# Reading a row tile's expert number one step earlier on TensorE, in a graph and mixture-of-experts layer

## The edit

The instruction that reads the expert number of tile t into a register of TensorE moves from between the transposes and the second product to the head of the step, before the first layer of tile t+1. In the last tile, behind the loop, it moves ahead of two semaphore waits. Nothing else changes.

```diff
                 for k in range(4):
                     t = 4 * i + k
+                    ex = pe.value_load(expI[0:1, ds(t, 1)], min_val=0, max_val=X - 1)
                     hidden(t + 1, k + 1)
                     pe.wait_ge(s_ztin[k % 2], 32 * i + 16 * (k // 2 + 2))
                     turn_z(t + 2, k + 2)
-                    ex = pe.value_load(expI[0:1, ds(t, 1)], min_val=0, max_val=X - 1)
                     pe.wait_ge(f_hTe, t + 3)
                     pe.wait_ge(f_yo, t + 1)
                     for c in range(FC):
                         a = pe.matmul(ps_y2[k % 2], hT[k % 2][:, c, :], w2s[:, ds(ex, 1), c, :].rearrange("p o f -> p (o f)"),
                                       start=(c == 0), stop=(c == FC - 1))
                     a.then_inc(f_y, 1)
+            ex = pe.value_load(expI[0:1, FT - 1:FT], min_val=0, max_val=X - 1)
             pe.wait_ge(f_hTe, FT + 2)
             pe.wait_ge(f_yo, FT)
-            ex = pe.value_load(expI[0:1, FT - 1:FT], min_val=0, max_val=X - 1)
```

## The computation

```python
topk_vals, topk_idx = jax.lax.top_k(gate_logits, K)                        # K = 2 of E = 16 experts
topk_w = jax.nn.softmax(topk_vals, axis=-1)
h = jax.nn.relu(jnp.einsum('bsh,ehf->bsef', x, w1) + b1)                   # 256 -> 512
expert_out = jnp.einsum('bsef,efh->bseh', h, w2) + b2                      # 512 -> 256
sel = jnp.take_along_axis(expert_out, topk_idx[:, :, :, None], axis=2)
moe = jnp.sum(topk_w[..., None] * sel, axis=2)
y = x + moe                                                                # then a layer norm
```

## The kernel as it stood

| | |
|---|---|
| time, median of three | 2320.89 us |
| span of the profiled execution | 2504.8 us |
| TensorE busy (matmul, weight load) | 1933.7 us, 1281.9 us |
| VectorE, ScalarE, GpSimd busy | 1523.4, 1094.8, 1365.7 us |
| first layer, line 2101 | 1808 recorded matmuls, 223.5 us |
| second product, line 2121 | 896 recorded matmuls, 223.8 us |
| expert loop in the profile | from about 1925 to 2407 us |
| TensorE in 2040 to 2290 us | 238.02 of 250.00 us busy, granted clock 1.00 |
| the other engines there | VectorE 92.72, ScalarE 115.38, GpSimd 115.88 us; DMA share 0.53 |

### Its profile

The page is one execution under the profiler, slowest core; times in us unless marked ns, Lnnn a source line. Parts: engine busy times, 40 slices in busy tenths (PEclk is TensorE's granted clock), DMA queues, the critical chain, the costliest instruction groups (busy, mean ns, idle before and its releaser), DMA issues.

```text
span 2504.8 us, 43129 instructions
## 1 busy us (share of the span) xinstructions
PE 1933.7 (77%) x11937; PEld 1281.9 (51%) x11938; DVE 1523.4 (61%) x3822; ACT 1094.8 (44%) x3069; POOL 1365.7 (55%) x1265
## 2 busy tenths in 40 slices
PE   5656765788889888788888888887553999999940
PEld 3434542455555554444444434445453888888830
DVE  6988888888888888444444444555343333333348
ACT  4635552333333333445554455444441444444433
POOL 1263444776677766666666666663553455433333
PEclk8768888899999999899999999997555999999975
DMA  8300001222232222233333333346453455555574
GB/s 298 127 29 23 28 28 27 87 88 86 87 90 87 89 88 86 85 97 95 93 95 93 95 99 95 92 93 123 158 184 104 91 95 95 95 95 95 94 201 154
DMA packets 160920, 248.21 MB, mean 99 GB/s; under 512 B 26161, under 2 KB 122803, under 8 KB 160756
## 3 DMA queue, kind: packets, MB, share of 16 engines
q0 software_dynamic: 64496, 144.32, 23.4%
q1 hardware_dynamic: 93300, 99.37, 13.0%
q10 hardware_dynamic: 2960, 2.57, 0.3%
HBM read 182.25 MB, written 63.91 MB: 98 GB/s over the span
## 4 chain that ended last, share of the span: by engine, by line
PE 35%; issue 7%; another core or an unknown queue 7%; ACT 5%; DVE 5%; DMA 1%; ACTq 1%; DVEq 0%; SPq 0%; POOL 0%; POOLq 0%
PE bqk L2121 9%; PE bank L2101 8%; PE b L1852 4%; PE bank L1977 3%; PE bqk L1988 2%; PE b L1866 2%; ACT big L934 2%; ACT big L993 1%; PE bank L2061 1%; PE b L2091 1%; ACT mid L993 1%; PE b L1854 1%; DVE big L1634 1%; DVE st L1160 1%
## 5 line engine op out<-in xcount | busy, mean ns | idle before, releaser
L795 POOL DMA_INDIRECT big<-xn_dram,big x832 | 854.4, 1027 | 426.3 <-issue 220.6
L1852 PE MATMUL b<-big 128*128 128x256 f32 x1468 | 420.7, 414 | 25.2 <-issue 14.9
L1852 PEld LDWEIGHTS b<-big 128*128 128x128 f32 x1468 | 276.1, 203 | 202.6 <-issue 107.4
L1400 DVE TENSOR_TENSOR acc<-acc,b 128x256 f32 x465 | 193.3, 416 | 302.2 <-PE b L1852 152.8
L824 POOL DMA_INDIRECT sum_dram<-mid,idxy x113 | 175.4, 1552 | 279.1 <-ACT mid L1067 218.8
L934 ACT ACTIVATE big<-big 128x128 f32<-128x128 f32 x832 | 265.3, 401 | 41.4 <-DVE big L1376 17.8
L2121 PE MATMUL bqk<-big,mid 128*128 x896 | 223.8, 393 | 25.8 <-issue 24.4
L2101 PEld LDWEIGHTS bank<-late,mid 128*128 128x128 f32 x1808 | 223.3, 195 | 5.9
L2101 PE MATMUL bank<-late,mid 128*128 128x128 f32 x1808 | 223.5, 278 | 0.0
L993 ACT ACTIVATE big<-bank 128x512 f32<-128x512 f32 (+1 forms) x208 | 104.8, 576 | 235.8 <-remote 82.7
L2121 PEld LDWEIGHTS bqk<-big,mid 128*128 128x128 f32 x896 | 162.1, 191 | 65.5 <-issue 46.6
(11 more groups left out here) (336 smaller groups left out, 3493.3 us busy)
## 6 DMA issues: line engine op xcount, KB each, us to landing
big<-w SPq DMA_DIRECT2D x32, 512.0 KB
mid<-z_dram SPq DMA_DIRECT2D x114, 130.0 KB, 2.1
mid<-b SPq DMA_DIRECT2D x113, 128.0 KB
big<-xn_dram,big POOLq DMA_INDIRECT x832
sum_dram<-mid SPq DMA_DIRECT2D x19, 640.0 KB, 13.6
big<-sum_dram SPq DMA_DIRECT2D x18, 640.0 KB, 8.9
acc<-x_pad SPq DMA_DIRECT2D x10, 640.0 KB, 6.8
xn_dram<-big SPq DMA_DIRECT2D x9, 640.0 KB, 3.2
```

The lines of the kernel that those rows point to most:

```text
L795: pool.indirect_dma_start(out=gx[t % GB], out_offset=None, in_=xn_dram, in_offset=bass.IndirectOffsetOnAxis(ap=dstA[:, t:t + 1], axis=0)). ...
L1400: v.tensor_tensor(mine, mine, ps_pair[p % 2][:, C * j:C * (j + 1)], ALU.add).then_inc(s_add, 1)
L1852: a = pe.matmul(ps_pair[p % 2][:, 0:C], wd[t % (2 * EB)], gx[t % GB], start=(j == 0), stop=(j == 1))
```

## On the chip

Change in run time: -1.7%.

The kernel with the read moved takes 2280.97 us (median of four runs, 2279.13 to 2283.11) against 2320.68 us: ratio 0.9832, 95% interval 0.982 to 0.9845, so 39.7 us less. The profiled execution of before was 2504.8 us long, and that of after 2281.3; the surplus lies ahead of the expert loop (it began at 1925 us there and at 1740 us here), so the loops are compared, not the spans. From the first transposes in the loop to the last it is 468.0 us before and 430.4 us after: 37.6 of the 39.7 us.

A forecast was written before the change was run, and what follows sets the result against it. The prediction took TensorE as nearly always at work in the expert loop, with a gap from the value load. Of 45 us of gap 19 would stay, so 2321 - 26 = 2295 us, range 2279 to 2315.

The forecast's parts named there:

- the size of the gap: Ahead of the second product in the expert loop: about 0.4 us a tile, 45 us over 112 tiles.
- The read owns the gap ahead of the second product: On TensorE in the expert loop: the gap belongs to the value load, no other engine causes it; 0.50 us in one tile.
- The gap is the read's time less a lead of two short transposes and a few first-layer matmuls: At the old place: the read takes 0.56 us, the sequencer leads only by two transposes and a few 0.12 us matmuls.
- A lead of 1.1 us behind the second product covers the read: At the new place: queued matmuls of 0.2 us each give a 1.1 us lead, which covers the moved 0.56 us.
- 19 us were to stay as remainders: Gap left after the move: 0.1 us in 84 tiles (8 us), 0.4 us in 28 with the loop's branch (11 us).
- Nothing else should take the place of the gap: In the expert loop: a tile's vector, scalar and DMA work overlaps the gap, so no new wait replaces it.
- Slower by 14 us, since load, branch and waits outlast the lead: At the end of each turn of four: 0.5 us more gap on 28 tiles, 2335 us; chance of slower 0.05.

The follow-up runs named there:

- 2270.5 us: Changed kernel, with VectorE preparing tile t+2's row numbers right behind tile t's sum and SyncE asking for rows ahead of the bias: 2270.5 us, ratio 0.9793.

## Review

### Why the prediction was right, and where its reasoning was not

The forecast was 2295 us, 26 us less than 2321, with a range of 2279 to 2315; measured were 2280.97 us, 39.7 us less. The direction and the range held, but the gain was half as large again as forecast, and the time lies 2 us inside the lower end. That the number held is in part luck: the size of the gap was read off the trace and was right (45 us forecast, 46.6 measured over the loop), while how it was said to arise was wrong, and two other terms were wrong in opposite directions.

**The main cause.** In the expert loop TensorE's sequencer stops ahead of the transposes until their rows have landed, and the read stood behind that stop. So its time lay on a ring of two tiles: landing, read, second product, sum and weight copy on VectorE, row numbers, SyncE's own read, the 2.1 us load, the next landing in that buffer. The ring, not the array (3.73 us a tile), set the pace: 8.50 us for two tiles before, 7.83 after, and 56 x 0.67 = 37.5 us is the gain of the loop; of the ring's parts only that from landing to second product became shorter, from 1.12 to 0.38 us. That it is the ring was shown from three sides. With the read left at its old place, but the row numbers prepared ahead of VectorE's weight copy and the rows asked for ahead of the bias on SyncE, the kernel took 2275.16 us, no slower than with the read moved. With the read between first layer and transposes, just ahead of the stop, it took 2280.13 us. And with a second read on SyncE, which has nothing to do with TensorE's queue, it took 2338.19 us, against 2319.38 without.

**The read owns the gap ahead of the second product.** True as far as it went: with no read in the loop the kernel took 2279.34 us, and the gap's 46.6 us over the loop fell to nothing that the profile lists.

**The gap is the read's time less a lead of two short transposes and a few first-layer matmuls.** Wrong, and this is the step that failed. By that sum the place between first layer and transposes should have gained almost nothing, and it gained all 39 us. The lead there was not the depth of a queue but how early the rows had landed: the sequencer's next instruction started 0.041 us after the landing in all kernels. With two reads at the old place (2356.66 us) they left no gap in a tile whose rows came 1.7 us early, and 1.58 us in one whose rows came 0.2 us early. The Trainium skill (Perfetto Trace Analysis, "Tensor Engine Instruction (MATMUL, LD_WEIGHTS)") has the sequencer go on once it has pushed a matmul into the wait queue, before its semaphores are satisfied. The trace does not show that here: whatever stood behind the transposes, with their wait against a register's value, started only after the landing. Whether it is the register in the wait, or a wait that finds another still open, was not tried.

**A lead of 1.1 us behind the second product covers the read.** Right: the read at the head of the step cost 1.6 us against none at all, and a second read there 11.5 us more, 0.1 us a tile.

**19 us were to stay as remainders, 0.1 us in 84 tiles and 0.4 us in the 28 at a loop end.** This is the term that was mis-sized, by 16.6 us too much. The remainder at the first layer was 2.4 us, loop ends included.

**Nothing else should take the place of the gap.** Wrong, by 8.6 us: the transposes' wait for rows grew from 2.7 to 11.3 us on the weight loads' row. The step did not count the ring. In the first 49 tiles a tile took 3.97 us and in the others 3.81, since GpSimd's additions of beta, which run beside the first ones, stretch VectorE's weight copy from 0.69 to as much as 1.52 us; with the read moved and without these additions the kernel took 2271.92 us. The last two errors had opposite signs: of the gap's 46.6 us, 11.0 were given back, not 19.

**Slower by 14 us, since load, branch and waits outlast the lead.** It did not come; the first layer's gap was the 2.4 us above.

What stays open: the second read on SyncE cost 18.8 us and not the 28 that 56 x 0.5 would be, and 7.6 us in the version with the read moved and the rows asked for earlier, where none was expected. The remainder of 2270.5 us over the array's floor (111 x 0.04 us, about 4 us in the loop) was not followed. Why the sequencer stops at the wait for the rows is open, as said above.

### What to carry to other kernels

Ask of a gap marked "issue" on TensorE not only what its sequencer does there but what it had to wait for just before: here a register read behind the wait for the rows started at their landing, 0.041 us after it, also when the array had another 0.9 us of work queued. Where a trace shows that, put reads ahead of the wait, not just ahead of their use. And when buffers alternate, follow one of them around once, through every engine's own reads and the DMA: if that ring is longer than the array's work for as many tiles, each station of it costs its time, even on an engine that stands waiting for a third of it. And follow it all the way round after an edit: what one station gives, another can take (earlier row numbers alone: 2319.37 us, with the loads of rows 0.2 us longer behind those of the bias; with the rows asked for ahead of the bias too, 2275.16).

### What the runs showed that I had not expected

- TensorE's sequencer started the instruction behind the transposes 0.041 us after the rows had landed, with the landing 0.07 or 0.9 us ahead of the array.
- The read's middle part, the load of the value, took 0.30 us at the new place and 0.36 (up to 0.61) at the old one, median of 112.
- A VectorE copy of 128x1024 elements took 0.69 us alone and up to 1.52 us beside a GpSimd addition of 128x256.
- An added 0.5 us on SyncE, which waited for 167 of the loop's 480 us, made the whole kernel 18.8 us slower.
- A load of rows asked for right behind the load of a bias took 2.33 us instead of 2.12 (means).
